# Two rounds of a gated graph update: another order at the start, at the seam between the rounds and at the end

## The chip, the cores and the metric

One core of one Trainium2 chip runs the whole kernel as one program. The metric is the device time in microseconds (us) of an execution; three runs of the kernel before took 1130.69, 1130.59 and 1128.98 us, so the median is 1130.59 us.

## The reference, cut to what matters

The input x has 100000 rows of 128 floats; 25000 edges (src, dst) are sorted by dst. Two rounds of a gated update run over the rows that receive an edge, and a LayerNorm of x plus the result closes the work.

```python
for t in range(2):
    m = concat([h[src], h[dst]]) @ W_msg[t].T + b_msg[t]
    agg = segment_sum(m, dst)
    gi = agg @ W_ih[t].T + b_ih[t]
    gh = h @ W_hh[t].T + b_hh[t]
    r = sigmoid(ir + hr); z = sigmoid(iz + hz)
    n = tanh(inn + r * hn)
    h = where(has_msg, (1 - z) * n + z * h, h)
x = layernorm(x + h)
```

The setup scales the three biases. A row that receives no edge keeps h = x, so its result is the LayerNorm of twice its own row.

## The kernel before, in words

The edges are cut into NB = 49 blocks of 512 slots (four tiles of 128). A step g is one block of one round: g = 0 to 48 is round 1, g = 49 to 97 is round 2. Each engine has its order of work written out by hand, and semaphores tie the orders together.

**TensorE (PE)**. `gates(g)` (L572) makes the four gate sums of a block in four PSUM banks: psR (L582 to L590), psI, psZ and psN (L593 to L604). Nine of its twelve products are float32, 128 by 512; the three small ones add the biases times the degree. `turn_src` (L553) and `turn_dst` transpose the gathered rows; `back` (L606) transposes the finished block into psH. A step of the loop (from L681) first turns block g+1, then makes the gates of g, does a search unit where one is due, and copies back block g-1. Gates of block 0 therefore stand behind both transposes of block 1.

**VectorE (DVE)**. A step is `update` of the block before (L1012, L1016), the running sums over edges (`scan_src`, L969; `scan_dst`, L978, in round 1; `times_deg`, L986, in round 2), `reset_h` (L992), `add_input` (L998) and `h_minus_n` (L1005). Between them stand the statistics of the LayerNorm of all rows of x (L875) and, every second step or so, a chain of twelve small operations for the inverse root (L1021 to L1035). In round 2 `final_row` (L1181) and `y_stats` (L1188) do the LayerNorm of the finished blocks two blocks behind, and `y_root` the root for two blocks at a time.

**ScalarE (ACT)**. A step has `evac_h`, `sigmoid_r` (L741), `tanh` (L753), `sigmoid_z` (L748), `evac_rows` (L759) and up to 16 `ln_apply` (L767); in round 2 `f_apply` (L827) scales and shifts a finished block.

**GpSimd (POOL)** issues the indirect DMAs: in round 1 eight gathers per block (src and dst rows), in round 2 four gathers per block from a table in HBM and four scatters of finished blocks (L476), which run eight blocks behind the gathers (OUT_LAG). Gather buffers form a ring of four. The first gather of round 2 waits until the rows of the last block of round 1 are stored.

**SyncE (SP)** issues all plain DMAs, in order: LayerNorm loads and stores, spills, the rows of the masks and degrees.

**The search.** For round 2 each src must be found in the table. 66 units of three tiles do this: ACT marks (`mark_above`, L781, two instructions), PE multiplies (`find_rows`, L632, twelve small f16 products in bank psV), ACT sums signs (`sum_signs`, L789, in the next step), DVE takes a base (`take_base`, L1071) and after each fourth unit places the result (`place`). `UNIT_STEP` puts 24 units into steps 10 to 45 of round 1 (UNITS_1 = 24) and one into each of the first 42 steps of round 2.

**The start.** DVE computes statistics of two early tiles, then waits for the lists of edges and makes the index planes; PE transposes these, DVE copies them (L905, L906), and only then may POOL gather block 1. PE and DVE make the combined weights from W_msg and W_ih, and a row form of the bias (`bias_rows`).

Of the kernel before, what the change touches and what calls it, by code (L numbers as in the profile page):

```python
# [5 lines left out]
P = 128  # L6
# [7 lines left out]
UNITS_1 = 24  # L14
# [17 lines left out]
def build(nc, x, src, dst, W_msg, b_msg, W_ih, W_hh, b_ih, b_hh, out):  # L32
# [16 lines left out]
    assert SUBS - QUADS * QUAD == 2  # L49
# [14 lines left out]
    UNIT_STEP = [10 + u * 37 // UNITS_1 for u in range(UNITS_1)] + [NB + u for u in range(UNITS - UNITS_1)]  # L64
    UNIT_OF = {g: u for u, g in enumerate(UNIT_STEP)}
    assert len(UNIT_OF) == UNITS and UNIT_STEP[UNITS_1 - 1] < NB - 1 and UNIT_STEP[-1] < 2 * NB - 6

    ctx = ExitStack()
    with ctx:
# [49 lines left out]
        src_bc = [sb(f"src_bc{k}", [P, UNIT * P]) for k in range(2)]  # L119
# [88 lines left out]
        srcbc_in = sems("srcbc_in", 2)  # L208
# [58 lines left out]
        def unit_tiles(u):  # L267
            return range(u * UNIT, min(NT, (u + 1) * UNIT))

# [8 lines left out]
        def _(sp):  # L278
# [52 lines left out]
            def src_load(u):  # L331
                k, t = u % 2, unit_tiles(u)
                n = len(t) * P
                if u >= 2:
                    sp.wait_ge(above_ready, u - 1)
                sp.dma_start(src_bc[k][:, 0:n], srcf_d[:, t[0] * P:t[0] * P + n].broadcast_to([P, n]))\
                  .then_inc(srcbc_in[k], 16)
# [54 lines left out]
            src_load(0)  # L392
            src_load(1)

            for b in range(NB):
                if 2 <= b:
                    rows_store(b - 2)
                row_load(b + 2)
                if b < AHEAD:
                    spill(b + 1)  # L400
                if AHEAD - 1 <= b < LAST - 1:
                    spill(b + 2)
                if b in UNIT_OF and UNIT_OF[b] + 2 < UNITS:
                    src_load(UNIT_OF[b] + 2)
                stream(b)
# [16 lines left out]
            xd_load(1)  # L422
            for b in range(NB):
# [5 lines left out]
                if u is not None and u + 2 < UNITS:  # L429
                    src_load(u + 2)  # L430
# [67 lines left out]
        def _(pe):  # L498
# [28 lines left out]
            nc.tensor.transpose(psH[:, 0:16], brow[0:16, :], ident[0:16, 0:16]).then_inc(b_turned, 1)  # L527
            pe.wait_ge(idx_f, 1)
            for k, f in enumerate((f_src, f_node, f_out)):
                for c in range(2):  # L530
                    to = (psZ, psN, psI)[k]
                    last = nc.tensor.transpose(to[:, c * P:(c + 1) * P], f[:, c * P:(c + 1) * P], ident)
            last.then_inc(idx_t, 1)
            pe.wait_ge(ends_ready, 1)
            for k, f in enumerate((f_local, f_head)):
                for c in range(2):
                    last = nc.tensor.matmul(psV[0:1, (2 * k + c) * P:(2 * k + c + 1) * P],
                                            f[:, c * P + P - 1:c * P + P], ident, start=True, stop=True)
            last.then_inc(ends_row, 1)
            pe.wait_ge(idx_ready, 1)  # L540
            pe.wait_ge(bm_ready, 1)
            pe.wait_ge(w_copied, 2)
            mult_msg(0, 0, psZ)
            mult_msg(0, 1, psN)
# [5 lines left out]
            mult_bias(0, psI)  # L550
# [20 lines left out]
            def gates(g):  # L571
# [32 lines left out]
                nc.tensor.matmul(psZ[:, :], WD[t][:, z_], dhT[v][:, :], start=False, stop=True).then_inc(z_done, 1)  # L604

# [15 lines left out]
            def find_rows(u):  # L621
                pe.wait_ge(above_ready, u + 1)
                if u >= 1:
                    pe.wait_ge(signs_done, u)
                    pe.wait_ge(base_done, u)
                else:
                    pe.wait_ge(tables_ready, 1)
                for i in range(len(unit_tiles(u))):
                    n = 0
                    for c in range(2):  # L630
                        for tab in (hi_tab, lo_tab):
                            last = nc.tensor.matmul(psV[:, i * (P + 1):(i + 1) * (P + 1)],  # L632
# [46 lines left out]
            pe.wait_ge(w_taken, 2)  # L679
            pe.wait_ge(w_copied, 3)  # L680
            for g in range(2 * NB):  # L681
# [3 lines left out]
                elif NB < g + 1 < 2 * NB:  # L685
# [16 lines left out]
        def _(act):  # L702
# [70 lines left out]
            def mark_above(u):  # L773
                n = len(unit_tiles(u)) * P
                act.wait_ge(srcbc_in[u % 2], (u // 2 + 1) * 16)
# [4 lines left out]
                for c in range(2):  # L780
                    last = nc.scalar.activation(above[c][0:rank(c), 0:n], src_bc[u % 2][0:rank(c), 0:n], ACT.Sign,  # L781
# [3 lines left out]
            def sum_signs(u):  # L785
                act.wait_ge(found, u + 1)
                for i, t in enumerate(unit_tiles(u)):
                    V = psV[:, i * (P + 1):i * (P + 1) + P]
# [17 lines left out]
            for b in range(NB):  # L806
                if b + 1 < NB:
# [9 lines left out]
                if b >= 1:  # L817
                    evac_rows(b - 1)
                ln_apply(b, 14, None)
            evac_rows(LAST)  # L820

# [9 lines left out]
            for b in range(NB):  # L831
# [4 lines left out]
                if b >= 4:  # L836
                    f_apply(b - 4)
# [4 lines left out]
            for b in range(NB - 4, NB):  # L842
# [3 lines left out]
        def _(dve):  # L846
# [33 lines left out]
            piece_stats([(s, j) for s in range(EARLY) for j in range(SUB // 2)])  # L880
# [8 lines left out]
            for c in range(2):  # L889
# [4 lines left out]
                                           op0=ALU.mult, op1=ALU.add).then_inc(idx_f, 1)  # L894
            for c in range(2):
# [8 lines left out]
            for k, a in enumerate((psZ, psN, psI)):  # L904
                last = nc.vector.tensor_copy(idx[:, k, :], a[:, 0:NT])  # L905
            nc.vector.tensor_scalar(srcq[:, :], psZ[:, 0:NT], 0.25, None, ALU.mult).then_inc(idx_ready, 1)  # L906

            dve.wait_ge(b_turned, 1)
            link(nc.vector.tensor_copy(bcol, psH[:, 0:16]))
            for t in range(2):  # L910
                for c in range(2):
                    last = nc.vector.tensor_copy(bm_rep[t][:, c, :],
                                                 bcol[:, 2 * t + c:2 * t + c + 1].broadcast_to([P, 6]))
            last.then_inc(bm_ready, 1)
# [3 lines left out]

            dve.wait_ge(ends_row, 1)
            link(nc.vector.tensor_copy(ends[0:1, :], psV[0:1, :]))  # L920
            nc.vector.tensor_tensor_scan(carry[0:1, 1:2 * P + 1], ends[0:1, 2 * P:4 * P], ends[0:1, 0:2 * P], 0.0,
                                         ALU.mult, ALU.add).then_inc(carry_row, 1)
            take(WA[0][:, :], psZ[:, 0:3 * P], 1)
# [19 lines left out]
            def bias_rows(t, n):  # L943
                take(bias_f[0:6, :], psI[0:6, 0:3 * P] if t == 0 else psV[0:6, 0:3 * P], n)
# [12 lines left out]

            for t in range(2):
# [108 lines left out]
            def take_base(u):  # L1067
# [4 lines left out]
                                      psV[:, 0:n * (P + 1)].rearrange("p (a b) -> p a b", b=P + 1)[:, :, P:P + 1])\  # L1072
# [24 lines left out]

            def search(g):
                if g - 1 in UNIT_OF:
                    u = UNIT_OF[g - 1]  # L1100
                    take_base(u)
                    if u % BATCH == BATCH - 1 or u == UNITS - 1:
                        place(u // BATCH)
# [54 lines left out]
            bias_rows(0, 3).then_inc(w_ready, 1)  # L1158
            for b in range(NB):
                if b >= 1:  # L1160
                    update(b - 1)
                if b + 1 < NB:
# [9 lines left out]
                h_minus_n(b)  # L1172
                ln_stats(b, 7, None)
# [30 lines left out]

            scan_src(NB)
            times_deg(0)
            for b in range(NB):
                g = NB + b
                m = (b - 3) // 2
                if b >= 1:  # L1210
                    update(g - 1)
                if b + 1 < NB:
# [3 lines left out]
                if b >= 2:  # L1216
                    final_row(b - 2)
                    y_stats(b - 2)
# [3 lines left out]
                if b >= 3 and b % 2 == 1:  # L1222
                    y_root(m, range(0, 6))
                add_input(g)
                if b >= 3 and b % 2 == 1:
                    y_root(m, range(6, 12))
                ln_stats(g, 5, 7)
                h_minus_n(g)
                ln_stats(g, 7, None)
                ln_roots(g)  # L1230
# [27 lines left out]
```

## Time and profile before

| what | value |
|---|---|
| runs, median (lowest to highest) | 1130.59 us (1128.98 to 1130.69) |
| the profiled execution, its own time | 1129.45 us |
| its span, first to last instruction | 1127.7 us |
| mean granted TensorE clock | 0.972 |
| PE, DVE, ACT, POOL busy | 92%, 79%, 68%, 69% of the span |
| DMA over the span | 246.09 MB, mean 218 GB/s |

Busy shares are means over stages with different limits. Matmuls overlap in the pipeline, so the distance between the starts of two matmuls tells more than the duration of one. A step is best read as the distance between two starts of the first product of the gates (L582). A bracket at the end of a row is the idle time of that engine before the row, and what ended it.

### The profile page before, as it was taken

How to read it: one execution, taken by the hardware profiler on the slowest of the kernel's cores; microseconds unless marked ns; L12 is line 12 of the kernel's file. 1: busy time of each engine (PE TensorE's matmuls, PEld its weight loads, DVE VectorE, ACT ScalarE, POOL GpSimd, SP SyncE). 2: the span in 40 equal slices, each digit the busy share in tenths (PEclk: the TensorE clock that was granted, in tenths of full speed). 3: DMA queues.
4: the chain of work that ended last, by engine and by line, in shares of the span. 5: the costliest groups of instructions: out<-in, count | busy, mean ns of one | idle time of the engine just before them, and what ended most of it. 6: DMA issues, size and time to landing. Idle time of an engine off the chain costs nothing.

```text
span 1127.7 us, 15476 instructions
## 1 busy us (share of the span) xinstructions
PE 1036.9 (92%) x3895; PEld 506.1 (45%) x3895; DVE 890.4 (79%) x2171; ACT 762.6 (68%) x1904; POOL 783.0 (69%) x791
## 2 busy tenths in 40 slices
PE   4899999999999999999949999999999999999990
PEld 2444445544454444444414445444544454444440
DVE  6799988888879889788945877777777777877871
ACT  1486787899978989799856755555555555554341
POOL 5777777777777777763027277777777777777765
PEclk9899999999999999999978999999999999999995
DMA  6799889999898999989766544454444444444310
GB/s 190 232 314 300 305 289 321 304 353 341 298 343 294 345 328 319 308 313 333 263 228 194 185 137 137 132 138 120 137 134 133 127 138 132 139 116 117 114 48 31
DMA packets 118173, 246.09 MB, mean 218 GB/s; under 512 B 24762, under 2 KB 49193, under 8 KB 118084
## 3 DMA queue, kind: packets, MB, share of 16 engines
q1 hardware_dynamic: 89764, 193.51, 50.6%
q0 software_dynamic: 25088, 49.87, 15.8%
q10 hardware_dynamic: 3232, 1.72, 0.6%
q8 instruction: 32, 0.52, 0.2%
q14 instruction: 57, 0.47, 0.1%
HBM read 143.64 MB, written 102.93 MB: 219 GB/s over the span
## 4 chain that ended last, share of the span: by engine, by line
PE 43%; DVE 20%; ACT 19%; issue 8%; POOL 4%; DMA 3%; SPq 1%; DVEq 0%; ACTq 0%; POOLq 0%
ACT lnbuf L767 10%; DVE st L875 5%; PE psN L599 5%; PE psR L582 4%; PE psI L600 4%; PE psR L584 4%; PE psI L601 4%; PE psR L586 4%; PE psZ L604 4%; PE psZ L603 4%; PE psZ L602 4%; PE psV L632 2%; DVE aT L969 2%; POOL srcbuf L444 2%; PE psS L558 2%
## 5 line engine op out<-in xcount | busy, mean ns | idle before, releaser
L767 ACT ACTIVATE lnbuf<-lnbuf,small 128x128 f32<-128x128 f32 (+1 forms) x784 | 321.7, 488 | 9.7 <-DVE small L1035 8.8
L444 POOL DMA_INDIRECT srcbuf<-h_rows,pos x196 | 192.9, 984 | 125.9 <-DMA h_rows<-rows 61.4
L476 POOL DMA_INDIRECT out_rows<-h,idx x196 | 201.3, 1027 | 80.0 <-issue 58.2
L444 POOL DMA_INDIRECT srcbuf<-in_x,idx x192 | 191.3, 997 | 68.6 <-issue 58.0
L444 POOL DMA_INDIRECT dstbuf<-in_x,idx x192 | 188.3, 981 | 58.5 <-issue 55.5
L753 ACT ACTIVATE rn<-rn,bias 128x512 f32<-128x512 f32 x98 | 70.8, 722 | 145.0 <-DVE rn L998 144.9
L875 DVE BATCH_NORM_STATS2 st<-lnbuf 128x6 f32<-128x256 f32 x392 | 147.4, 418 | 8.9 <-DMA lnbuf<-in_x 8.9
L741 ACT ACTIVATE rn<-psR,bias 128x512 f32<-128x512 f32 x98 | 66.7, 681 | 105.5 <-PE psR L590 104.7
L969 DVE TENSOR_TENSOR_SCAN aT<-same,aT,psS 128x512 f32<-128x512 bf16 x96 | 122.1, 1272 | 4.1 <-PE psS L558 4.1
L1012 DVE TENSOR_TENSOR dd<-zz,dd 128x512 f32<-128x512 f32 x98 | 67.9, 693 | 72.3 <-ACT zz L748 71.2
L601 PE MATMUL psI<-dhT,WD 128*128 128x512 f32 x196 | 102.4, 605 | 0.0
L600 PE MATMUL psI<-aT,WA 128*128 128x512 f32 x196 | 102.4, 605 | 0.0
L584 PE MATMUL psR<-aT,WA 128*128 128x512 f32 x196 | 101.9, 602 | 0.0
L586 PE MATMUL psR<-dhT,WD 128*128 128x512 f32 x196 | 100.5, 594 | 0.0
L604 PE MATMUL psZ<-dhT,WD 128*128 128x512 f32 x196 | 100.1, 592 | 0.0
L603 PE MATMUL psZ<-aT,WA 128*128 128x512 f32 x196 | 100.1, 592 | 0.0
L748 ACT ACTIVATE zz<-psZ,bias 128x512 f32<-128x512 f32 x98 | 66.5, 678 | 46.9 <-PE psZ L604 46.9
L992 DVE SCALAR_TENSOR_TENSOR rn<-psN,bias,rn 128x512 f32<-128x512 f32 x98 | 72.6, 740 | 27.1 <-PE psN L599 26.7
L827 ACT ACTIVATE h<-h,f_small 128x128 f32<-128x128 f32 x196 | 80.0, 482 | 5.3 <-DVE f_small L1035 5.3
L998 DVE TENSOR_TENSOR rn<-rn,psI 128x512 f32<-128x512 f32 x98 | 66.3, 677 | 14.4 <-PE psI L601 12.5
L558 PE MATMUL psS<-idw,srcbuf 128*128 128x128 f32 x392 | 59.9, 275 | 16.5 <-DMA srcbuf<-h_rows,pos 15.4
L781 ACT ACTIVATE above<-src_bc,edge_col 128x384 f16<-128x384 f32 (+1 forms) x132 | 73.3, 610 | 0.0
(192 smaller groups left out, 1851.3 us busy)
## 6 DMA issues: line engine op xcount, KB each, us to landing
lnbuf<-in_x SPq DMA_DIRECT2D x97, 512.0 KB, 7.0
out_rows<-lnbuf SPq DMA_DIRECT2D x97, 512.0 KB, 6.2
same<-rows_d SPq DMA_DIRECT2D x98, 128.0 KB
h_rows<-srcbuf SPq DMA_DIRECT2D x49, 256.0 KB, 4.5
xd_spill<-dstbuf SPq DMA_DIRECT2D x49, 256.0 KB, 4.9
h_rows<-rows SPq DMA_DIRECT2D x49, 256.0 KB
deg_rep<-deg_d SPq DMA_DIRECT2D x49, 256.0 KB, 3.4
dstbuf<-xd_spill SPq DMA_DIRECT2D x49, 256.0 KB, 2.8
```

Of the source, the lines that this page charges most:

```text
L444: nc.gpsimd.indirect_dma_start(out=buf[:, tcol(t)], out_offset=None, in_=rows_of, in_offset=bass.IndirectOffsetOnAxis(ap=index(t), axis=0) ...
L476: nc.gpsimd.indirect_dma_start(out=out, out_offset=bass.IndirectOffsetOnAxis(ap=idx[:, 2, c:c + 1], axis=0), in_=h1[:, tcol(c)], in_offset ...
L558: last = nc.tensor.transpose(psS[:, tcol(t)], srcbuf[k][:, tcol(t)], ident)
L584: nc.tensor.matmul(psR[:, :], WA[t][:, r_], aT[v][:, :], start=False, stop=False)
L586: nc.tensor.matmul(psR[:, :], WD[t][:, r_], dhT[v][:, :], start=False, stop=False)
L600: nc.tensor.matmul(psI[:, :], WA[t][:, n_], aT[v][:, :], start=False, stop=False)
L601: nc.tensor.matmul(psI[:, :], WD[t][:, n_], dhT[v][:, :], start=False, stop=True).then_inc(i_done, 1)
L603: nc.tensor.matmul(psZ[:, :], WA[t][:, z_], aT[v][:, :], start=False, stop=False)
L604: nc.tensor.matmul(psZ[:, :], WD[t][:, z_], dhT[v][:, :], start=False, stop=True).then_inc(z_done, 1)
L767: last = nc.scalar.activation(lnbuf[s % LN_RING][0:n, r, :], lnbuf[s % LN_RING][0:n, r, :], ACT.Identity, bias=small[v][0:n, 4, c:c + 1], ...
L875: last = nc.vector.bn_stats(st[v][0:n, s % QUAD * (SUB // 2) + j, :], lnbuf[k][0:n, 2 * j:2 * j + 2, :].rearrange("p r f -> p f r"))
L969: nc.vector.tensor_tensor_scan(aT[v][:, :], same[v][:, :], psS[:, :], aT[1 - v][:, SLOTS - 1:SLOTS] if b >= 1 else 0.0, ALU.mult, ALU.add) ...
```

## The change

Eight edits come together. (1) At the start DVE's eight early statistics go behind the bias rows of round 1, and the small bias copies go ahead of the list planes that follow the index planes. (2) PE makes the product for WA ahead of the index transposes, WD behind them; the transposes go to other banks. (3) Block 0 goes through its gates before block 1 is transposed; ACT's evacuation and DVE's scans of block 1 move behind block 0's `sigmoid_z` and `h_minus_n`. (4) Round 1 holds 19 search units instead of 24, spread over the same steps; four units (19 to 22) are done between the rounds, alternating over two banks; round 2 starts at unit 23 and so has 43. (5) The search has three load buffers instead of two. (6) The gates of the first block of round 2 come in two parts: all products that don't need the gathered rows, then three that do. `times_deg(0)` goes ahead of the scan, and the second block's transpose, scan and `times_deg` go behind the first block's gates and `h_minus_n`. (7) In round 2 `back(g-1)` moves into `gates(g)`, ahead of the products of psZ; `final_row` and `y_stats` follow one block behind instead of two, behind `add_input`; `y_root` runs whole at the end of even steps; `f_apply` comes one step earlier. (8) So only one block is left for the end.

```diff
-UNITS_1 = 24
+UNITS_1 = 19
+UNITS_2 = 4
...
+    BETWEEN = range(UNITS_1, UNITS_1 + UNITS_2)
...
+        def unit_bank(u):
+            return psD if u >= UNITS_1 and (u - UNITS_1) % 2 == 0 else psV
...
             xd_load(1)
+            for u in BETWEEN:
+                src_load(u + 3)
...
+            pe.wait_ge(w_copied, 2)
+            mult_msg(0, 0, psZ)
             pe.wait_ge(idx_f, 1)
...
+            mult_msg(0, 1, psN)
             pe.wait_ge(ends_ready, 1)
...
+                if t == 1 and b >= 1:
+                    back(g - 1)
                 nc.tensor.matmul(psZ[:, :], WH[t][:, P:2 * P], h, start=False, stop=False)
...
+            def first_gates(part):
+                g, t, v, d = NB, 1, NB % 2, NB % 3
...
+                if part == 0:
...
+                    pe.wait_ge(scanned, g + 1)
+                    nc.tensor.matmul(psR[:, :], WD[t][:, r_], dhT[v][:, :], start=False, stop=False)
...
+                else:
+                    pe.wait_ge(scan_a, g + 1)
+                    nc.tensor.matmul(psR[:, :], WA[t][:, r_], aT[v][:, :], start=False, stop=True).then_inc(r_done, 1)
+                    nc.tensor.matmul(psI[:, :], WA[t][:, n_], aT[v][:, :], start=False, stop=True).then_inc(i_done, 1)
+                    nc.tensor.matmul(psZ[:, :], WA[t][:, z_], aT[v][:, :], start=False, stop=True).then_inc(z_done, 1)
...
             turn_src(0)
             turn_dst(0)
-            pe.wait_ge(w_taken, 2)
-            pe.wait_ge(w_copied, 3)
+            pe.wait_ge(w_taken, 3)
+            gates(0)
...
                 if g == NB:
-                    pe.wait_ge(w_taken, 5)
-                gates(g)
+                    first_gates(1)
+                elif g >= 1:
+                    gates(g)
+                if g == NB:
+                    turn_src(g + 1)
...
-                if g >= 1 and g != NB:
+                if 1 <= g < NB:
                     back(g - 1)
                 if g == LAST:
+                    find_rows(BETWEEN[0])
                     back(g)
+                    first_gates(0)
+                    for u in BETWEEN[1:]:
+                        find_rows(u)
                     turn_src(NB)
...
                 ln_apply(b, 14, None)
+            mark_above(BETWEEN[0])
             evac_rows(LAST)
+            for u in BETWEEN[1:]:
+                mark_above(u)
+                sum_signs(u - 1)
+            sum_signs(BETWEEN[-1])
...
-                if b >= 4:
-                    f_apply(b - 4)
+                if b >= 3:
+                    f_apply(b - 3)
...
-            piece_stats([(s, j) for s in range(EARLY) for j in range(SUB // 2)])
             dve.wait_ge(lists_in, LISTS * 16)
...
             bias_rows(0, 3).then_inc(w_ready, 1)
+            piece_stats([(s, j) for s in range(EARLY) for j in range(SUB // 2)])
...
                 h_minus_n(b)
+                if b == 0:
+                    scan_src(1)
+                    scan_dst(1)
...
+            dve.wait_ge(z_done, NB - 1)
+            times_deg(0)
+            for u in BETWEEN:
+                settle(u)
             scan_src(NB)
-            times_deg(0)
...
-                if b >= 2:
-                    final_row(b - 2)
-                    y_stats(b - 2)
                 ln_stats(g, 0, 2)
...
                 add_input(g)
-                if b >= 3 and b % 2 == 1:
-                    y_root(m, range(6, 12))
+                if b >= 1:
+                    final_row(b - 1)
+                    y_stats(b - 1)
                 ln_stats(g, 5, 7)
                 h_minus_n(g)
+                if b == 0:
+                    scan_src(g + 1)
+                    times_deg(b + 1)
                 ln_stats(g, 7, None)
                 ln_roots(g)
+                if b >= 2 and b % 2 == 0:
+                    y_root((b - 2) // 2, range(ROOT_STEPS))
             update(2 * NB - 1)
-            for b in range(NB - 2, NB):
-                final_row(b)
-                y_stats(b)
-            y_root((NB - 3) // 2, range(ROOT_STEPS))
-            y_root((NB - 1) // 2, range(ROOT_STEPS), 1)
+            final_row(LAST)
+            y_stats(LAST)
+            y_root(LAST // 2, range(ROOT_STEPS), 1)
```

## Rows read from the trace of the kernel before

**Rows 1.** Windows by stage: from:to and length, busy of PE, PEld, DVE, ACT, POOL, PEclk, DMA, GB/s.

```profile
160.15:552.40 392.25, 378.83 (x1466) 187.54 (x1465) 338.01 (x793) 351.50 (x893) 271.11 (x276) 1.00 0.93 320
564.96:595.62 30.66, 11.95 (x40) 5.90 (x38) 12.32 (x32) 14.80 (x35) 10.03 (x11) 0.73 0.64 211
595.62:651.77 56.15, 54.61 (x203) 25.98 (x203) 43.38 (x121) 42.39 (x112) 28.48 (x29) 0.93 0.61 191
651.77:1087.15 435.38, 435.38 (x1681) 210.99 (x1680) 338.26 (x825) 235.07 (x599) 334.09 (x332) 1.00 0.45 127
1087.15:1127.70 40.55, 9.90 (x31) 4.28 (x29) 13.06 (x42) 10.33 (x24) 21.56 (x22) 0.67 0.09 30
```

**Rows 2.** PE's timeline: first product of three steps running; the first step has a unit.

```profile
444.06 1.02 PE L582 MATMUL psR<-hT,WH 128*128 128x512 f32 x2
...
454.74 1.02 PE L582 MATMUL psR<-hT,WH 128*128 128x512 f32 x2
...
464.72 1.02 PE L582 MATMUL psR<-hT,WH 128*128 128x512 f32 x2
```

**Rows 3.** Waits, 160 to 552 us: us in total, times, longest.

```profile
PE psZ L596 <- ACT zz L748: 12.8, 16, 1.9
DVE base L1071 <- ACT psV L789: 11.0, 10, 1.1
```

**Rows 4.** The chain that ended last, around 274 us: the sign sums of a unit.

```profile
274.52 1.04 ACT psV L789 x6
```

**Rows 5.** Timeline of the start.

```profile
10.90 2.74 DVE L875 BATCH_NORM_STATS2 st<-lnbuf 128x6 f32<-128x256 f32 x8 [7.81 <-DMA lnbuf<-in_x]
...
18.97 0.95 POOL L444 DMA_INDIRECT srcbuf<-in_x,idx  x1 [4.67 <-DVE srcq L906]
...
31.79 1.12 PE L568 MATMUL psD<-idw,dstbuf 128*128 128x128 f32 x4 [4.99 <-DMA dstbuf<-in_x,idx]
...
44.54 0.66 PE L568 MATMUL psD<-idw,dstbuf 128*128 128x128 f32 x4 [0.42 <-DMA dstbuf<-in_x,idx]
```

**Rows 6.** PE's timeline after a hole of 2.05 us at the first search unit.

```profile
150.87 0.38 PE L596 MATMUL psZ<-degl,WB 6*128 6x512 bf16 x1 [2.05 <-ACT zz L748]
...
152.15 1.65 PE L600 MATMUL psI<-aT,WA 128*128 128x512 f32 x2
...
156.42 1.02 PE L603 MATMUL psZ<-aT,WA 128*128 128x512 f32 x2
157.28 1.02 PE L604 MATMUL psZ<-dhT,WD 128*128 128x512 f32 x2
```

**Rows 7.** Timeline of the seam between the rounds.

```profile
577.49 0.66 PE L618 MATMUL psH<-idw,h 128*128 128x128 f32 x4 [3.26 <-DVE h L1016]
...
578.67 1.11 ACT L781 ACTIVATE above<-src_bc,edge_col 128x384 f16<-128x384 f32 x2
...
579.17 1.10 SPq L329 DMA_DIRECT2D deg_rep<-deg_d  x2
...
588.79 1.11 PE L558 MATMUL psS<-idw,srcbuf 128*128 128x128 f32 x4 [10.64 <-DMA srcbuf<-h_rows,pos]
...
600.67 0.69 ACT L741 ACTIVATE rn<-psR,bias 128x512 f32<-128x512 f32 x1 [19.35 <-PE psR L590]
```

**Rows 8.** DMA issues: queue, op, count, KB each, median us to landing.

```profile
deg_rep<-deg_d SPq DMA_DIRECT2D x49, 256.0 KB, 3.4
```

**Rows 9.** Timeline of the end.

```profile
1093.26 0.98 POOL L476 DMA_INDIRECT out_rows<-h,idx  x1 [4.08 <-ACT h L827]
...
1101.04 0.15 DVE L1021 TENSOR_SCALAR f_small<-f_st 128x8 f32<-128x8 f32 x1
...
1103.57 4.72 ACT L827 ACTIVATE h<-h,f_small 128x128 f32<-128x128 f32 x12 [5.33 <-DVE f_small L1035]
...
1106.01 0.98 POOL L476 DMA_INDIRECT out_rows<-h,idx  x1 [1.19 <-ACT h L827]
...
1120.16 0.98 POOL L476 DMA_INDIRECT out_rows<-h,idx  x1 [0.30 <-issue]
```

More of the change, by code:

```diff
@@ L63, in build @@
     assert BATCH_BLOCKS * TILES == BATCH * UNIT
-    UNIT_STEP = [10 + u * 37 // UNITS_1 for u in range(UNITS_1)] + [NB + u for u in range(UNITS - UNITS_1)]
-    UNIT_OF = {g: u for u, g in enumerate(UNIT_STEP)}
-    assert len(UNIT_OF) == UNITS and UNIT_STEP[UNITS_1 - 1] < NB - 1 and UNIT_STEP[-1] < 2 * NB - 6
+    UNIT_STEP = [10 + u * 37 // UNITS_1 for u in range(UNITS_1)] + [NB + u for u in range(UNITS - UNITS_1 - UNITS_2)]
+    UNIT_OF = {g: u + (UNITS_2 if g >= NB else 0) for u, g in enumerate(UNIT_STEP)}
+    BETWEEN = range(UNITS_1, UNITS_1 + UNITS_2)
+    assert len(UNIT_OF) == UNITS - UNITS_2 and UNIT_STEP[UNITS_1 - 1] < NB - 1 and UNIT_STEP[-1] < 2 * NB - 6
     ctx = ExitStack()
@@ L118, in build @@
         above = [sb(f"above{c}", [P, UNIT * P], F16) for c in range(2)]
-        src_bc = [sb(f"src_bc{k}", [P, UNIT * P]) for k in range(2)]
+        src_bc = [sb(f"src_bc{k}", [P, UNIT * P]) for k in range(3)]
         hi_tab = [sb(f"hi_tab{c}", [P, P + 1], F16) for c in range(2)]
@@ L391, in _ @@
             sp.wait_ge(srcf_out, 2 * 16)
-            src_load(0)
-            src_load(1)
+            for u in range(3):
+                src_load(u)
             for b in range(NB):
@@ L428, in _ @@
                 u = UNIT_OF.get(NB + b)
-                if u is not None and u + 2 < UNITS:
-                    src_load(u + 2)
+                if u is not None and u + 3 < UNITS:
+                    src_load(u + 3)
                 stream(NB + b)
@@ L780, in mark_above @@
                 for c in range(2):
-                    last = nc.scalar.activation(above[c][0:rank(c), 0:n], src_bc[u % 2][0:rank(c), 0:n], ACT.Sign,
+                    last = nc.scalar.activation(above[c][0:rank(c), 0:n], src_bc[u % 3][0:rank(c), 0:n], ACT.Sign,
                                                 bias=edge_col[0:rank(c), c:c + 1])
@@ L841, in _ @@
                 sigmoid_z(g)
-            for b in range(NB - 4, NB):
+            for b in range(NB - 3, NB):
                 f_apply(b)
@@ L894, in _ @@
                                            op0=ALU.mult, op1=ALU.add).then_inc(idx_f, 1)
+            dve.wait_ge(b_turned, 1)
+            link(nc.vector.tensor_copy(bcol, psH[:, 0:16]))
+            for t in range(2):
+                for c in range(2):
+                    last = nc.vector.tensor_copy(bm_rep[t][:, c, :],
+                                                 bcol[:, 2 * t + c:2 * t + c + 1].broadcast_to([P, 6]))
+            last.then_inc(bm_ready, 1)
             for c in range(2):
@@ L903, in _ @@
             dve.wait_ge(idx_t, 1)
[L904 to L914, printed above, removed]
+            for k in range(3):
+                last = nc.vector.tensor_copy(idx[:, k, :], idx_bank(k)[:, 0:NT])
+            nc.vector.tensor_scalar(srcq[:, :], idx_bank(0)[:, 0:NT], 0.25, None, ALU.mult).then_inc(idx_ready, 1)
             def take(to, from_, n):
@@ L917, in take @@
                 return nc.vector.tensor_copy(to, from_).then_inc(w_taken, 1)
+            take(WA[0][:, :], psZ[:, 0:3 * P], 1)
             dve.wait_ge(ends_row, 1)
-            link(nc.vector.tensor_copy(ends[0:1, :], psV[0:1, :]))
+            link(nc.vector.tensor_copy(ends[0:1, :], psS[0:1, :]))
             nc.vector.tensor_tensor_scan(carry[0:1, 1:2 * P + 1], ends[0:1, 2 * P:4 * P], ends[0:1, 0:2 * P], 0.0,
                                          ALU.mult, ALU.add).then_inc(carry_row, 1)
-            take(WA[0][:, :], psZ[:, 0:3 * P], 1)
             take(WD[0][:, :], psN[:, 0:3 * P], 2)
```

90 lines of the change are left out of this document (54 added, 36 removed).

## The prediction

> **What bounds the kernel now.** I read the busy shares first (PE 92% of the span), then the windows by stage [rows 1], which say where the rest is. From 651.77 to 1087.15 PE is busy for the whole 435.38 us: there PE sets the time. Round 1 from 160.15 to 552.40 is nearly so. The seam from 564.96 to 595.62 is one step of 30.66 us, and after PE's last gates begin 40.55 us are left, of which PE uses 9.90.
>
> The price of a step comes from two steps side by side [rows 2]: 10.68 us with a search unit, 9.98 without, so a unit costs PE 0.70 us. The window of round 1 holds 36 steps (11 to 46), 23 with a unit: 36 x 9.98 + 23 x 0.70 = 375.4 us. It lasted 392.25, so 16.8 us are waits. PE names 12.8 of them as the wait for `sigmoid_z`, and DVE waited 11.0 us for ACT's sign sums [rows 3]: a unit's sums (1.04 us [rows 4]) stand on ACT ahead of `tanh`, DVE's base stands behind them, and so one loop through ACT and DVE gets longer than PE's step.
>
> **The start.** DVE waits 7.81 us for a load, spends 2.74 us on eight statistics, and only then makes the planes that let POOL gather block 1 at 18.97, after 4.67 us of idleness [rows 5]. With the statistics behind the bias rows the planes come at least 2.74 us earlier; more than 4.67 POOL cannot gain, as its queue was busy before. WA's product now stands ahead of PE's index transposes and eats part of any more. I take 2.7. Block 0's gates no longer wait for block 1 (now 4.99 us [rows 5]), but I give that nothing: the gates of block 1 still stand behind the transposes of block 2, which already now wait for its gather at 44.54. They can come 2.7 earlier and no more. The price is a hole ahead of them, since block 1's scans now stand behind block 0's `h_minus_n`. A hole costs clock: after one of 2.05 us three products took from 152.15 to 156.42, 4.27 us instead of 3 x 0.86 [rows 6], so 1.7 more at the lower of the two rates. I charge half of it. Start: -2.0; ends -3.5 and +1.0. The eight moved statistics lie in DVE's wait for block 0's gates; SP's third search load is one more issue ahead of loads with several us to spare.
>
> **Units in round 1.** Five fewer: 5 x 0.70 = -3.5, since PE is the bound there. The waits should shrink too: 24 units fill two of three steps, so marks and sums of two units meet in one step; 19 fill every other. The root chains remain, and where they fall on a step with sums, waits remain. I take a third of 16.8, -5.5; ends 0 and -13.
>
> **The seam.** Now: copy back of block 48 at 577.49, 0.66 us; first sigmoid of round 2 at 600.67, after 19.35 us of idle ACT [rows 7]. After: `mark_above(19)`, 1.11 us [rows 7], and its `find_rows`, 0.70, stand ahead of that copy back. ACT is free at about 577.2, so the rows leave 1.7 late, and POOL's first gather and SP's load of degrees with them. SP issues that load at 579.17 [rows 7] and it lands in 3.4 us [rows 8]: 579.2 + 1.7 + 3.4 = 584.3; `times_deg(0)` 0.7 more: 585.0. Then part 0 of the gates, five products of 0.86, one of 0.96 counted among them, and three small ones at 0.22: 5.2 us at the full rate. PE has been idle, so I add 2.1 for a start at half rate: 592.3. Three units follow in a chain: `find_rows` 0.85 with its latency, marks 1.11, and a sum of 1.04 that ACT puts between the marks: about 5.0, so 597.3. The last two sums end at 598.7, DVE's base, then the scan (1.2): 600.1; one product: the sigmoid may start at 601.1 instead of 600.7. The gather and its transposes are hidden behind this. So four units ride along and the first sigmoid comes no sooner.
>
> What is late next: the second block's scan now stands behind the first's `h_minus_n`, which is some 5 us behind the sigmoid (sigmoid, statistics, `reset_h`, `add_input`, `tanh`, 0.7 each and five statistics). The scan ends near 607.3 and block 50's gates begin at 608.2. Now, window 595.62 to 651.77 holds steps 49 to 53; its first step began at 595.62 and took one unit, half-rate products and 11.8 us, to 607.4. That is +0.8. The hole ahead of block 50's gates costs 2.0 of clock. In step 51 DVE has two root chains of the LayerNorm, and the change puts `y_root` behind them (2.5 us: from 1101.04 to ACT's start at 1103.57 [rows 9]); `update(51)` comes late, and PE, which now wants it for `back` ahead of psZ, stands still some 3.4 plus 1.9 of clock. The window of now also lost: 56.15 against 5 x 9.55 + 5 x 0.70 = 51.3, of which 3.4 in step 53 goes. Net +2.0. Seam: 0.8 + 2.0 + 2.0 = +4.8; ends -4.7 (no half rate, nothing late in step 51) and +9.
>
> SP's loads for units 24 and 25 wait for marks, with the next block's masks and degrees behind them, until about 596.6; those loads waited for a scan as late as this before.
>
> **Round 2.** One unit more: +0.7. `back` moves within PE's order, at no cost as long as `update(g-1)` is done 6 us into the step; I put it at 4.5 where `y_root` stands ahead of it. POOL is busy throughout, and its gathers are ahead.
>
> **The end.** Now ACT starts the last three blocks at 1103.57, after DVE's root, and POOL issues their twelve scatters without a break from 1106.01 to the one at 1120.16 [rows 9]. With `y_root` right behind block 48's `h_minus_n` (near 1096.3) the root is done at 1098.9, and POOL can start at 1101.3. POOL's idle 4.08 before 1093.26 goes as well, since `f_apply` comes a step sooner. `y_root` delays the last update by 2.5, hidden under eight scatters of 1.29; without POOL's queue it would show in full. End: -4.5; ends -2 and -5.3 (the two idle times of POOL, 4.08 and 1.19).
>
> **The sum.** -2.0 - 3.5 - 5.5 + 4.8 + 0.7 - 4.5 = -10.0. The profiled execution took 1129.45 us, so 1119.45; the median of the runs lies 1.1 above it, so 1120.5.
>
> On the holes: PE fell to half rate after 2.05 us of idleness [rows 6], while the copy back at 577.49, after 3.26 us, ran its four transposes in 0.66, where those at 588.79, after 10.64 us, took 1.11 [rows 7]. So I charge three of the five holes. The Trainium skill, "TensorE: Matmul & The Clock Gate", Part 1, calls the half rate the default state, which only activity releases; by that rule the two others would pay too, and the sum would be 1124.
>
> **The rivals.**
> - *The seam is a gain* (0.20). Full rate through part 0 and the units, no stall in step 51: seam -4.7 instead of +4.8. For it: PE's work there is short and ACT idle; against it: three chains in series. 1111.
> - *Every hole at half rate* (0.12). The two holes I left out (within block 0's gates, and ahead of the chain of units) at 1.7 each: +3.4. 1124.
> - *The waits of round 1 stay* (0.11). They come from the root chains and not from the units, so the change takes only PE's 3.5 there: +5.5. For it: the longest waits follow steps with a root. 1126.
> - *Slower: the copy back becomes a wait* (0.10). In every even step of round 2 `y_root` (2.5) delays `update`; from 6.0 us into the step on, PE stands still ahead of psZ, in some 22 steps. An overrun of 0.5 eats the gain; one of 1.0 costs 22: 1142. Against it: 1.5 us of room by my count.
>
> **How the numbers follow.** The forecast has 0.47, with a range of its own of 1115 to 1125. The whole range, 1111 to 1128, leaves out half of the first rival and the last. A measurement of this kernel can tell 0.2% (2.3 us) from no change. Faster: 0.47 + 0.20 + 0.12 and part of 0.11, about 0.84; same 0.06; slower 0.10.
>
> **What would show it.** The gates of block 1 should start near 42 instead of 45; round 1's waits in steps 11 to 46 fall to about 11 us; the first sigmoid of round 2 stays some 36 us after the start of block 48's gates (now 35.7), with a hole ahead of block 50; POOL's last twelve scatters begin about 5 us sooner against PE's last gates. Wrong I would be if PE waits in even steps of round 2, if the seam's first sigmoid comes 5 us sooner, or if the waits of round 1 don't move.

## The result: 4 us faster where 10 were forecast

The kernel before took 1129.01 us and the changed one 1124.94 us, medians of 14 runs each; the ratio is 0.9967, 95% interval 0.9957 to 0.9978, so 2.5 to 4.9 us less. The profiled execution of the changed kernel took 1126.19 us with a span of 1124.4, against 1129.45 and 1127.7 before. The time lies in the forecast's own range of 1115 to 1125, at its very end, and on the forecast side of no change; the gain is 4 of the 10 us forecast.

Windows of the changed kernel by stage, cut at the same products as [rows 1]; columns as there:

```profile
156.64:546.41 389.77, 375.69 (x1407) 184.53 (x1406) 338.37 (x782) 343.06 (x858) 270.27 (x275) 1.00 0.92 320
546.41:555.98 9.57, 9.28 (x28) 3.92 (x26) 8.35 (x17) 8.90 (x21) 0.00 (x0) 1.00 0.71 269
555.98:605.50 49.52, 33.31 (x125) 15.83 (x124) 21.70 (x60) 30.59 (x84) 20.41 (x22) 0.76 0.57 196
605.50:652.66 47.16, 42.77 (x166) 20.66 (x165) 39.91 (x119) 38.03 (x102) 19.48 (x19) 0.96 0.62 194
652.66:1088.89 436.23, 436.23 (x1694) 209.71 (x1693) 338.27 (x826) 237.12 (x606) 333.77 (x335) 1.00 0.43 127
1088.89:1124.40 35.51, 10.39 (x30) 4.45 (x28) 11.89 (x39) 9.15 (x20) 19.84 (x19) 0.67 0.09 30
```

Compared by the starts of the first product of a step's gates (step 10 at 145.55 before and 143.74 after, step 48 at 564.96 and 555.98):

| stretch | before | after | change | forecast |
|---|---|---|---|---|
| start to step 10 | 145.55 | 143.74 | -1.8 | -2.0 |
| round 1, steps 10 to 47 | 419.41 | 412.24 | -7.2 | -9.0 |
| of it step 10 | 14.60 | 12.90 | -1.7 | |
| steps 11 to 46 | 392.25 | 389.77 | -2.5 | |
| step 47 | 12.56 | 9.57 | -3.0 | |
| the seam, steps 48 to 53 | 86.81 | 96.68 | +9.9 | +4.8 |
| of it steps 48 and 49 | 42.42 | 49.52 | +7.1 | |
| steps 50 to 53 | 44.39 | 47.16 | +2.8 | |
| steps 54 to 96 | 435.38 | 436.23 | +0.85 | +0.7 |
| from step 97's gates to the end | 40.55 | 35.51 | -5.0 | -4.5 |

The sum of the five stages is -3.3, the difference of the two spans. Start, round 2 and end came within 0.5 us of the forecast. Round 1 gave 1.8 us less, and the seam cost twice its price, 5.1 us more. This is the seam in the timeline of the changed kernel:

```profile
568.06 0.67 ACT L795 ACTIVATE zz<-psZ,bias 128x512 f32<-128x512 f32 x1
...
569.88 1.11 ACT L828 ACTIVATE above<-src_bc,edge_col 128x384 f16<-128x384 f32 x2
...
571.04 0.29 PE L672 MATMUL psD<-hi_tab,above 128*128 128x129 f16 x1 [5.33 <-ACT above L828]
...
572.32 1.06 PE L657 MATMUL psH<-idw,h 128*128 128x128 f32 x4
...
573.41 0.60 ACT L806 ACTIVATE rows<-psH 128x512 f32<-128x512 f32 x1 [2.42 <-PE psH L657]
...
574.40 0.92 SPq L337 DMA_DIRECT2D deg_rep<-deg_d  x2
...
578.80 0.69 DVE L1041 TENSOR_TENSOR dhT<-deg_rep,h 128x512 f32<-128x512 f32 x1 [8.62 <-DMA deg_rep<-deg_d]
...
579.54 2.08 PE L627 MATMUL psR<-dhT,WD 128*128 128x512 f32 x2 [4.46 <-DVE dhT L1041]
...
586.51 1.92 PE L637 MATMUL psZ<-h,WH 128*128 128x512 f32 x2
...
593.56 0.23 PE L672 MATMUL psV<-hi_tab,above 128*128 128x129 f16 x1 [1.27 <-ACT above L828]
...
595.76 1.22 DVE L1024 TENSOR_TENSOR_SCAN aT<-same,psS 128x512 f32<-128x512 bf16 x1
...
597.04 2.08 PE L641 MATMUL psR<-aT,WA 128*128 128x512 f32 x2 [2.17 <-DVE aT L1024]
...
599.15 0.69 ACT L788 ACTIVATE rn<-psR,bias 128x512 f32<-128x512 f32 x1 [1.00 <-PE psR L641]
...
605.50 1.02 PE L591 MATMUL psR<-h,WH 128*128 128x512 f32 x2
```

Read it downwards: the copy back's evacuation begins 5.35 us after the last sigmoid of round 1 (573.41 less 568.06), because marks and products of unit 19 stand ahead of it on ACT and on PE. The load of degrees follows, then part 0 of the gates. Behind an idle time of 5.33 us PE's products run at half rate (the 1.2 GHz level; the granted clock is 0.50 from 571.04 to 574.00 and 0.53 over part 0): its pairs of products show 1.9 to 2.1 us, not the 1.02 of [rows 2], and part 0, from its first product that needs the degrees, lasts from 579.54 to 589.30, 9.76 us. The product of WA (597.04) is at half rate again. The first sigmoid comes 43.17 us after step 48's start; before it was 35.71 [rows 1, 7].

The rest of the seam's loss is one wait, in step 52. It replaces the slow step 53 of before; PE falls to half rate behind it:

```profile
636.64 1.12 PE L657 MATMUL psH<-idw,hT 128*128 128x128 f32 x4 [4.39 <-DVE hT L1071]
637.55 1.92 PE L613 MATMUL psZ<-h,WH 128*128 128x512 f32 x2
```

At the end POOL, which had idled 4.08 us and then waited for the root [rows 9], still waits twice for ACT, 2.35 and 1.02 us, but now has only the last four scatters tied to the last root, and issues from 1102.77 without a break. Its last twelve scatters begin 13.9 us after PE's last gates, before 18.9:

```profile
1094.99 0.98 POOL L486 DMA_INDIRECT out_rows<-h,idx  x1 [2.35 <-ACT h L881]
...
1100.33 3.18 ACT L881 ACTIVATE h<-h,f_small 128x128 f32<-128x128 f32 x8 [1.44 <-DVE f_small L1090]
...
1102.77 0.98 POOL L486 DMA_INDIRECT out_rows<-h,idx  x1 [1.02 <-ACT h L881]
...
1107.12 1.65 ACT L881 ACTIVATE h<-h,f_small 128x128 f32<-128x128 f32 x4 [3.61 <-DVE f_small L1090]
...
1116.93 0.98 POOL L486 DMA_INDIRECT out_rows<-h,idx  x1 [0.30 <-issue]
```

### The profile page after: what moved, and what is told of

Its sections match the earlier page's. It is cut to its first block, busy times and chain, and to the rows that moved or that the text cites. A ratio compares the mean times of both kernels' runs of the same rounds, so it can differ in the third digit from the quotient of the medians.

```text
span 1124.4 us, 15476 instructions
## 1 busy us (share of the span) xinstructions
PE 1044.2 (93%) x3895; PEld 506.1 (45%) x3895; DVE 891.2 (79%) x2171; ACT 763.5 (68%) x1904; POOL 781.8 (70%) x791
## 4 chain that ended last, share of the span: by engine, by line
PE 48%; DVE 22%; ACT 16%; issue 8%; DMA 2%; POOL 2%; ACTq 0%; SPq 0%; DVEq 0%; POOLq 0%
ACT lnbuf L814 9%; DVE st L929 5%; PE psN L608 5%; PE psR L591 4%; PE psZ L613 4%; PE psR L593 4%; PE psR L595 4%; PE psZ L614 4%; PE psI L610 4%; PE psZ L615 4%; PE psI L609 4%; DVE aT L1024 3%; DVE dhT L1033 2%; PE psH L657 2%; DVE rn L1047 2%
```

## The experiments

All are timed against the kernel before, on one chip for each group; the changed kernel stands at 0.9967 on that scale, from the runs of the result. Readings in us of one stretch are of one profiled execution each. "Round 1" below is steps 10 to 47 and "the seam" steps 48 to 53. Round 1 repeats well: 419.4 and 419.5 us in the two profiled executions with the old units, 411.0 to 412.6 (mean 411.7) in the five with the changed kernel's.

**Units back in round 1** (v1_units_back).

```diff
-UNITS_1 = 19
-UNITS_2 = 4
+UNITS_1 = 23
+UNITS_2 = 0
...
-                    find_rows(BETWEEN[0])
                     back(g)
                     first_gates(0)
-                    for u in BETWEEN[1:]:
-                        find_rows(u)
...
-            mark_above(BETWEEN[0])
             evac_rows(LAST)
-            for u in BETWEEN[1:]:
-                mark_above(u)
-                sum_signs(u - 1)
-            sum_signs(BETWEEN[-1])
```

> The changed kernel, but with all 23 units in round 1 again and none between the rounds. Theory (the seam became long because marks, sums and products of the four units stand in one chain with the copy back and the scan): from the start of block 48's gates to block 54's the time falls from 96.7 us to about 88 to 90; round 1 (block 10's gates to block 48's) grows from 412.2 to about 416 to 419, and the total is within 3 us of the changed kernel, so about 0.995 to 0.998 of the kernel before. Rival (the units between the rounds fill idle time and the seam is long for another reason, such as the later scan of block 1): the stretch to block 54 stays above 94 us and the total is 4 us or more above the changed kernel.

Ratio 0.9945 (0.993 to 0.996), 2.5 us below the changed kernel by the two ratios. The seam fell to 87.62 us (41.63 and 45.99), by 9.1; round 1 grew to 416.8, by 5.1 on the mean above. So the theory holds, with the seam's gain and the total a little beyond its ranges: four units cost 1.3 us each in round 1 and 2.3 each between the rounds. Step 47 took 9.60 here too, although four of the five units were back.

**Copy back first** (v2_copy_first).

```diff
-                    find_rows(BETWEEN[0])
                     back(g)
+                    find_rows(BETWEEN[0])
                     first_gates(0)
...
-            mark_above(BETWEEN[0])
             evac_rows(LAST)
+            mark_above(BETWEEN[0])
```

> The changed kernel, with block 48's copy back ahead of unit 19's marks and products, on ACT and on PE. Theory (the copy back held up by the unit delays the load of degrees and with it the first gates): the copy back's end falls from 5.35 to about 2.9 us after the last sigmoid of round 1, the degrees' load follows it, part 0 of the gates begins some 2.4 us sooner, and the total falls by about 2.4 us. Rival (the chain of units sets the time, and starts no sooner): the load comes sooner, but the first sigmoid of round 2 stays within 0.7 us of where it is, and the total with it.

Ratio 0.994 (0.9923 to 0.9958), about 3 us less. The evacuation begins 3.33 us after the last sigmoid, not 5.35, and the first sigmoid of round 2 comes 40.95 us after step 48's start, 2.2 sooner. Part 0 still runs at half rate (9.48 us). The theory holds.

**PE kept busy in the seam** (v3_pe_kept_busy). The added transposes compute nothing that is used. The 16 stand behind the transposes of the first gathered rows, ahead of the product of WA, and not ahead of the copy back, as the text below has it.

```diff
                 if g == LAST:
+                    fill(psS, 36)
                     find_rows(BETWEEN[0])
...
                     nc.tensor.matmul(psR[:, :], WH[t][:, 0:P], h, start=True, stop=False)
+                    fill(psS, 32)
                     pe.wait_ge(scanned, g + 1)
...
                     turn_src(NB)
+                    pe.wait_ge(rows_ready, NB)
+                    fill(psH, 16)
```

> The changed kernel, with PE kept busy in the seam's waits by transposes into a bank that nobody reads: 36 ahead of unit 19's products, 32 within the first gates of round 2 while they wait, 16 ahead of the copy back. Theory (half rate after the holes costs the time): the products of unit 19 and the transposes of the copy back run at the full rate, part 0 of the gates takes 5.2 to 5.8 us instead of 9.8, and the total falls by 4 to 5.5 us. Rival (the rate falls whatever PE does, or the load of degrees and the units' chain set the time): part 0 shortens by less than 1 us or the first sigmoid of round 2 stays within 1 us, and the total stays within 1.5 us, or rises by what the filler delays.

Ratio 0.9937 (0.9922 to 0.9951), about 3.4 us less. In its timeline the holes are shorter and the products at the full rate:

```profile
579.22 1.13 PE L632 MATMUL psR<-dhT,WD 128*128 128x512 f32 x2 [2.00 <-DVE dhT L1049]
...
583.70 1.02 PE L643 MATMUL psZ<-dhT,WD 128*128 128x512 f32 x2
584.56 0.22 PE L677 MATMUL psV<-hi_tab,above 128*128 128x129 f16 x1
...
593.22 1.02 PE L646 MATMUL psR<-aT,WA 128*128 128x512 f32 x2
```

Part 0 takes 5.34 us (579.22 to 584.56) instead of 9.76, at a granted clock of 1.00; steps 48 and 49 take 44.15 instead of 49.52. In the six profiled executions with these gates and no filler part 0 took 8.95 to 9.76 us. The theory holds for part 0; of the 5.4 us that steps 48 and 49 lose, the runs show 3.4, less than its 4 to 5.5.

**Units on the root steps** (v6_units_on_root_steps).

```diff
-    UNIT_STEP = [10 + u * 37 // UNITS_1 for u in range(UNITS_1)] + [NB + u for u in range(UNITS - UNITS_1 - UNITS_2)]
+    UNIT_STEP = [10, 11, 13, 15, 17, 19, 21, 23, 26, 28, 30, 32, 34, 36, 39, 41, 43, 45, 46] + [NB + u for u in range(UNITS - UNITS_1 - UNITS_2)]
```

> The changed kernel, with the 19 units of round 1 put on the steps that also hold the LayerNorm's root chains, so that marks fall on a root step and sums on the step without one. Theory (what is left of the waits in round 1 is a step in which a root chain and a unit's sums meet): steps 26 to 36 fall from 11.1 to about 10.75 us each, block 10's gates to block 48's fall from 412.2 to about 407 to 408.5, and the total by 4 to 5 us. Rival (the waits come from the loop through ACT and DVE whatever the pairing): within 1 us of 412.2, and the total too.

Ratio 0.9914 (0.9899 to 0.9929), 6 us less. Waits of the changed kernel and then of this one, 156 to 547 us; us in total, times, longest:

```profile
PE psZ L605 <- ACT zz L795: 13.7, 20, 2.0
...
DVE base L1126 <- ACT psV L836: 7.7, 7, 1.1
```

```profile
PE psZ L605 <- ACT zz L795: 4.3, 6, 1.6
...
DVE base L1126 <- ACT psV L836: 2.2, 2, 1.1
```

Round 1 took 404.4 us, 7.3 less than the mean, and 404.1 to 404.8 in the four later executions with these units. The gain lies where the placing differs: steps 10 to 25, with nearly the same units in both, took 173.0 and 173.3; steps 26 to 37, where the roots fall on even steps and each sum of the changed kernel met one, took 128.4 instead of 133.4; steps 38 to 46 took 93.8 instead of 95.9. PE's own work in steps 11 to 46 is 371.9 us in both kernels (36 x 9.98 and 18 x 0.70). Step 10 took 14.6 us here, and the waits with what they cost in clock came to 8.8; in the two executions with the changed kernel's units and the same step 10 they were 15.0 and 15.5 (17.9 in the changed kernel, whose step 10 took 12.9). Of the 8.8 that are left, 6.4 are two steps (17 and 34). The theory holds, and better than its number: what makes most of the waits is not the number of units but a step in which a root chain on DVE meets the sums of a unit. What makes the two slow steps that are left is not shown.

**The edits of the end alone** (v4_end_alone), from the kernel before:

```diff
+                if t == 1 and b >= 1:
+                    back(g - 1)
...
-                if b >= 2:
-                    final_row(b - 2)
-                    y_stats(b - 2)
...
+                if b >= 1:
+                    final_row(b - 1)
+                    y_stats(b - 1)
...
+                if b >= 2 and b % 2 == 0:
+                    y_root((b - 2) // 2, range(ROOT_STEPS))
```

> The kernel before with the edits of the end alone: copies back within the next block's gates, rows and statistics of y one block sooner, the root chain behind the LayerNorm's. Theory (these edits make both the gain at the end and the new wait in step 52): from block 97's gates to the end 40.55 becomes about 35.5, blocks 50 to 54 grow from 44.39 to 46 to 47.5, the total falls by 2 to 3.5 us (ratio 0.997 to 0.998). Rival (the wait in step 52 comes from the late seam of the changed kernel): blocks 50 to 54 stay within 0.7 us of 44.39 and the total falls by 4.5 to 5.5 us (ratio about 0.9955).

Ratio 0.9976 (0.9966 to 0.9986). The end took 35.52, 5.0 less. Blocks 50 to 54 took 44.97, 0.6 more, as the rival says: step 52 grew to 14.23 (its wait is 2.07), but step 53 lost its 3.4. The total lies where the theory put it, 1.6 to 3.8 us less; the stages behind round 1 give 4.0 less in the profile, just beyond. That difference is open; the stages decide: of step 52's 4.39 us wait about half (2.07) comes with the edits of the end, and the other half appears only behind the changed seam.

**The first root chain of y one step later** (v5_first_root_later).

```diff
-                if b >= 3:
+                if b == 4:
+                    f_apply(0)
+                if b >= 4:
                     f_apply(b - 3)
...
-                if b >= 2 and b % 2 == 0:
+                if b == 3:
+                    y_root(0, range(ROOT_STEPS))
+                elif b >= 4 and b % 2 == 0:
                     y_root((b - 2) // 2, range(ROOT_STEPS))
```

> The changed kernel with the first root chain of y behind block 52's statistics instead of block 51's, which already carries two root chains of the LayerNorm, and the first block's final products with the second's. Theory (the three chains in one step make the wait of 4.39 us in step 52): step 52 falls from 16.4 to 12 to 13.9 us, the total by 2.5 to 4 us, and the end stays. Rival (the wait comes from the two older chains and the later seam): step 52 falls by less than 1 us, or step 53 takes over what it loses; the total stays within 1 us.

Ratio 0.9931 (0.9918 to 0.9945), 4.1 us less. Step 52 took 12.46 instead of 16.42, its wait 2.00 instead of 4.39, step 53 stayed at 10.25. The theory holds; 2.0 us of wait remain.

**Three and four together** (v7_three_together: copy back first, PE kept busy, root steps; v10_four_together: with the later root chain). The filler is 36 transposes ahead of the copy back, 12 behind it, 20 in the first gates, 9 between units and 12 ahead of part 1.

> Three edits together: units on the root steps of round 1, block 48's copy back ahead of unit 19, and transposes that keep PE busy in the seam's waits, now also between the units. Theory (three separate costs): steps 11 to 46 take about 381 us, from block 48's gates to block 50's 49.5 becomes 41 to 43.5, and the total is 12 to 15 us below the kernel before (ratio 0.987 to 0.9895). Rival (the load of degrees or the gather sets the seam once the rate is up, so the two edits there overlap): 44 us or more from block 48's gates to block 50's, and a ratio of 0.9895 to 0.9915.

> The three edits together (units on root steps, copy back first, PE kept busy in the seam) and as the fourth the first root chain of y behind block 52's statistics. Theory (its 4 us are separate from the three): 3 to 4.5 us less than with the three, a ratio of 0.981 to 0.983. Rival (step 52's wait was already smaller with a shorter seam): 0.984 to 0.986.

The three: ratio 0.9852 (0.9837 to 0.9867), median 1112.63 us. Steps 11 to 46 took 381.06 and round 1 404.8, as the theory says, but steps 48 and 49 took 45.09, as the rival says: the first sigmoid came 25.6 us after the last one of round 1, with the filler alone 25.7. The rows show another reason than the rival's. Part 0 began 9.67 us after that last sigmoid, with the filler alone 10.65; what this gave was lost within part 0, which fell to half rate in spite of the filler and took 7.04 us:

```profile
570.89 1.13 PE L632 MATMUL psR<-dhT,WD 128*128 128x512 f32 x2 [1.19 <-DVE dhT L1052]
...
572.69 1.69 PE L640 MATMUL psN<-h,WH 128*128 128x512 f32 x2
574.18 1.91 PE L641 MATMUL psI<-dhT,WD 128*128 128x512 f32 x2
```

The filler ahead of part 0 is the same in the three later executions (v8, v10, v12); there part 0 took 5.34 us at a granted clock of 1.00, and the first sigmoid came 24.4 to 24.5 us after the last one of round 1. So the half rate here was one execution's, not the edit's.

The four: ratio 0.9826 (0.9803 to 0.9849), median 1110.73, the lowest of the study, 2.9 us below the three by the ratios, whose intervals overlap. Step 52 took 10.73, with 0.27 of wait left; but 1.7 us of the profile's gain is part 0's rate.

**Scan ahead of the last units** (v8_scan_ahead).

```diff
+                    find_rows(BETWEEN[1])
+                    fill(psH, 9)
                     turn_src(NB)
+                    find_rows(BETWEEN[2])
...
-            for u in BETWEEN:
+            for u in BETWEEN[:2]:
                 settle(u)
             scan_src(NB)
+            for u in BETWEEN[2:]:
+                settle(u)
```

> The same three edits, and the transposes and the scan of round 2's first rows ahead of units 21 and 22 instead of behind the last one's sums. Theory (the sums and the base of the last unit ahead of the scan set the first sigmoid): 1 to 2.5 us less than with the three edits alone. Rival (the gather lands so late that the scan cannot start sooner, and PE stands still ahead of the units): the same within 0.7 us, or slower by what the units wait.

Ratio 0.9861 (0.9845 to 0.9876): nothing gained, and the theory fell. WA's product did come sooner, 4.97 us behind part 0 instead of 7.74, but the first sigmoid did not: on ACT the sums and marks of the last units and rows of the LayerNorm stand ahead of it, and it began 3.8 us behind the start of that product, where the four together show 1.2. The wait only moved: PE stood still for 5.74 us ahead of block 50's gates, where it was 3.07 with the three edits.

**The second block's scan first** (v11_second_scan_first, and on top of the four v12_five_together).

```diff
-                if 1 <= b < LAST:
+                if b < LAST:
                     scan_src(g + 1)
                     times_deg(b + 1)
...
                 h_minus_n(g)
-                if b == 0:
-                    scan_src(g + 1)
-                    times_deg(b + 1)
```

> The changed kernel with one order undone: in round 2's first step DVE takes the second block's scan and degrees ahead of the first block's statistics and gate steps, as before, not behind its h_minus_n. Theory (that order delays block 50's gates for nothing): from block 48's gates to block 50's 49.5 becomes 46 to 47.5, step 50 grows by less than 1 us, the total falls by 2 to 3.5 us (ratio about 0.994). Rival (the scan and the degrees, 1.9 us, then stand ahead of block 49's own steps, and block 50's gates start early only to wait for the bank of the input part): block 48's gates to block 54's stay within 1 us of 96.7, and the ratio at 0.996 to 0.9975.

> The four edits together, and the second block's scan first. Theory: 2 to 3 us less than with the four. Rival: the same within 1 us, or 1 to 2 us more, as block 49's own steps come later.

Ratio 0.9985 (0.9974 to 0.9996): 2 us slower than the changed kernel; the seam took 99.92 us, 3.2 more. My theory fell, and the rival's mechanism held but its price was too mild. DVE now waits at the scan with block 49's own steps behind it, and block 50's gates stop at psZ for block 49's sigmoid:

```profile
604.81 1.28 DVE L1024 TENSOR_TENSOR_SCAN aT<-same,aT,psS 128x512 f32<-128x512 bf16 x1 [5.87 <-PE psS L567]
```

```profile
613.28 0.38 PE L605 MATMUL psZ<-degl,WB 6*128 6x512 bf16 x1 [3.25 <-ACT zz L795]
```

On top of the four it gave 0.9843 (0.9824 to 0.9861), no gain. The change's order here is worth about 2 us by the ratio; the 3.2 are of an execution 2.6 us above its median.

## Why the prediction was off

**The start** (-2.0) was right in its sum, -1.8 in the profile, out of two terms that both missed: block 1's gates began 3.9 us sooner (41.13 for 45.03; forecast 2.7), and that step then took 12.70 us instead of 10.32, at a granted clock of 0.81, so the hole ahead of it cost 2.4 and not the 0.85 charged. Step 10 starts at 143.3 to 145.3 us in the executions with the new start (mean of eleven 144.1) and at 145.0 and 145.6 in the two with the old, so the gain is about 1.2.

**Round 1** (-9.0, seen -7.2) failed in its step that PE sets the time there and that a third of the waits goes with the units. In steps 11 to 46 PE had its 3.5 us less to do, but the waits went from 16.8 to 17.9. Taken with step 10, whose 1.7 us only change places with them, steps 10 to 46 fell by 4.2 us in this pair of executions, and by 4.6 between the mean of the two with the old units and that of the five with the changed kernel's. PE's 3.5 are in this, so of the 5.5 us of waits about 1 came. That the loop through ACT and DVE sets the pace is seen in step 10. Behind a hole of 2.05 to 2.07 us it took 14.6 us in some executions and 12.9 in others, by PE's clock; but steps 10 to 25 together took 173.3 us in the two with the changed kernel's units and 14.6, and 173.3 to 173.5 in the three with 12.9. What PE lost at step 10 it did not have to wait later. So the -1.7 at step 10 is no gain of its own. The rival "the waits of round 1 stay" (-3.5 here) came closer to these 4.2 than the forecast did, and named the mechanism, root chains; units on the root steps showed it. Step 47's 3.0 I had not priced: with 24 units the sixth `place` falls on step 46, beside a root chain, and the kernel before waited 1.58 us for it there and then ran at half rate:

```profile
550.01 0.13 DVE L1071 COPY base<-psV 128x3 f32<-128x3 f32 x1
...
551.24 0.17 DVE L1096 TENSOR_TENSOR pos<-find,own 128x12 int32<-128x12 f32 x1
...
557.25 0.39 PE L596 MATMUL psZ<-degl,WB 6*128 6x512 bf16 x1 [1.58 <-ACT zz L748]
...
560.17 1.91 PE L601 MATMUL psI<-dhT,WD 128*128 128x512 f32 x2
```

With 23 units, as with 19, this is gone; with the old 24, in the kernel of the end alone, step 47 took 12.55. But 1.7 of the 3.0 only move on: the last sigmoid of round 1 comes 12.08 us after step 48's start instead of 10.36, with 23 units as with 19, since ACT and DVE are no earlier for it.

**The seam** (+4.8, seen +9.9) is the step that failed. The first sigmoid was to come 36.1 us after step 48's start and came at 43.17. The 7.1 us are the later last sigmoid (1.7, above); the copy back, which the unit holds up by 2.5 instead of 1.7, some 0.5 of it the half rate of its own transposes (0.8); the degrees, which take 5.14 from issue to part 0 instead of 4.1, why is not shown (1.0); part 0, which took 9.76 instead of 7.3, at half rate almost throughout where 2.1 us were added for a start at it (2.5; the prediction's products add up to 5.1 and not to its 5.2); and the product of WA at half rate (1.1). The chain of three units took 4.96, as forecast (5.0). The hole ahead of block 50 was 1.42 us and cost no clock, so the 2.0 charged there were saved. Block 50's gates followed the sigmoid by 6.35 us instead of 7.1, 0.8 less. Step 52's wait was seen, but its size was off: 3.4 forecast, 4.39 measured, and steps 50 to 53 cost 2.8 instead of 2.0. So the seam's miss is 7.1 - 0.8 - 2.0 + 0.8 = 5.1 us. Clock and order are shown by the filler, the copy back first and the units moved back. With the first root chain of y later, 2.0 us of step 52's wait remained; with the four together 0.27, so these come with the late seam and not from the two older root chains alone. Through which step of the seam is not shown.

The split of the first gates itself does gain: with no unit between the rounds (v1_units_back) the first sigmoid follows the last one of round 1 by 22.79 us, against 25.35 before. The units eat this and more.

**Clock and rule.** Beside the start of part 0 I charged three holes and let two go free. The Trainium skill, "TensorE: Matmul & The Clock Gate", Part 1, says that the lower rate is the default and that activity releases it. The traces agree where activity was added: part 0 fell from 9.76 to 5.34 us, and to the same 5.34 in three of the four later executions with filler; in one it took 7.04. By that rule I had written 1124, close to the median, yet by luck and not by its reason: it added 1.7 for each of two holes, while the loss lay in part 0, which was already charged, and in the copy back's transposes and WA's product, which were not; the products of the units, ahead of which one of the two holes lay, ran at a granted clock of 1.00 (589.30 to 595.00).

**Round 2 and the end** were right in place and size: +0.85 with PE busy throughout, so the rival of a wait in every even step did not come; and 5.0 less at the end, shown by the end alone as well.

## What to carry to other kernels

A task costs what its neighbours leave free: four units cost 5.1 us in round 1, and 9.1 between the rounds, where the engines wait for one another in one chain. Before counting how many small tasks to take out, lay their steps beside the other periodic work: moving some of them by a step was worth 7.3 us, taking four out 5.1. A saving ahead of a seam counts only as far as the slowest of its engines gets there sooner: of step 47's 3.0 us, 1.7 were gone at the last sigmoid.

## What the hardware showed unexpectedly

The same hole does not cost the same clock. In step 10 all thirteen profiled executions show a hole of 2.05 to 2.07 us on PE; in seven the products behind it ran at the full rate, in six at half (the kernel before among these [rows 6]). The first row is of the kernel with the copy back first, the second of that with units on root steps:

```profile
149.54 0.38 PE L605 MATMUL psZ<-degl,WB 6*128 6x512 bf16 x1 [2.07 <-ACT zz L795]
...
150.82 1.02 PE L609 MATMUL psI<-aT,WA 128*128 128x512 f32 x2
```

```profile
148.64 0.39 PE L605 MATMUL psZ<-degl,WB 6*128 6x512 bf16 x1 [2.06 <-ACT zz L795]
...
149.98 1.92 PE L609 MATMUL psI<-aT,WA 128*128 128x512 f32 x2
```

The code of this step is the same in both. The granted clock of one short stretch is thus no sign of an edit, and here, where PE does not set the pace, it is no cost either: the 1.7 us were given back within fifteen steps.
